# Edge-feature gathers issued between the row gathers of a unit, in the scan of a graph kernel

### What does this kernel compute?

```python
# layer L1: for each edge, in order
messages = mobius_add(x[src], -x[dst])
def body(out, em):
    m, idx = em
    return (out.at[idx].set(mobius_add(out[idx], m)), None)
total, _ = jax.lax.scan(body, out0, (messages, dst))
...
# layer L3: the sum of edge features
agg = jax.ops.segment_sum(edge_attr, receivers, num_segments=x.shape[0])
h = jax.nn.relu(jnp.concatenate([x, agg], axis=-1) @ W1 + b1)
x_new = h @ W2 + b2
```

### What does the change do?

GpSimd no longer issues all four ranks of a unit and then the edge gathers. It issues ranks 0 and 1, waits for the offsets and for TensorE to have added the last edge features, then issues the edge gathers of tiles 0 and 1, the rows of rank 2, the edge gathers of tiles 2 and 3, the rows of rank 3, and the edge gather of tile 4.

```diff
                         def body(g, u, n, w, in_):
-                            gather_unit(pool, u, n, m_tab, slot, rows, slots_in, rows_in, rows_free, marker)
-                            pool.wait_ge(offsets, u + 1)
-                            pool.wait_ge(added, u + 1)
-                            pool.sem_inc(marker, 1)
-                            for k in range(n):
-                                pool.indirect_dma_start(attr[k][:].rearrange("p r d -> p (r d)"), None, flat(edge_attr),
-                                                        bass.IndirectOffsetOnAxis(ap=offs[:, k:k + 1], axis=0)
-                                                        ).then_inc(attr_in[k], 16)
+                            for q in range(RB):
+                                gather_rank(pool, u, n, q, m_tab, slot, rows, slots_in, rows_in, rows_free, marker)
+                                if q == 1:
+                                    pool.wait_ge(offsets, u + 1)
+                                    pool.wait_ge(added, u + 1)
+                                    pool.sem_inc(marker, 1)
+                                for k in {1: (0, 1), 2: (2, 3), 3: (4,)}.get(q, ()):
+                                    if k < n:
+                                        pool.indirect_dma_start(attr[k][:].rearrange("p r d -> p (r d)"), None,
+                                                                flat(edge_attr),
+                                                                bass.IndirectOffsetOnAxis(ap=offs[:, k:k + 1], axis=0)
+                                                                ).then_inc(attr_in[k], 16)
```

### What did one profiled run look like?

How to read it: one execution, slowest core, us unless ns; L and a number is a source line. 1 busy time by engine, 2 the same in 40 slices (tenths; PEclk the granted TensorE clock), 3 DMA queues, 4 the chain that set the end, 5 groups by cost and what they waited for, 6 DMA issues and landing times. The chain is left out here.

```text
span 2994.6 us, 30117 instructions
## 1 busy us (share of the span) xinstructions
PE 977.2 (33%) x4790; PEld 644.1 (22%) x4790; DVE 1993.6 (67%) x10679; ACT 856.7 (29%) x1524; POOL 1306.8 (44%) x1467
## 2 busy tenths in 40 slices
PE   1105666689840232133233232310000000027644
PEld 1102333345520122122222221210000000013324
DVE  7946666633543788888989898745545544557765
ACT  0507999930000233143333333001111111100002
POOL 2030101123006775477777773157577777710003
PEclk9755777789975555555556555765555555558877
DMA  1000111134532333233353344134434454455520
GB/s 36 1 3 36 55 55 56 55 110 144 196 88 39 77 80 67 52 80 80 91 79 76 79 90 42 56 119 115 91 101 117 117 103 108 117 112 166 165 71 26
DMA packets 160212, 250.60 MB, mean 84 GB/s; under 512 B 93843, under 2 KB 111962, under 8 KB 160108
## 3 DMA queue, kind: packets, MB, share of 16 engines
q0 software_dynamic: 55072, 116.41, 19.0%
q1 hardware_dynamic: 79468, 93.74, 10.0%
q10 hardware_dynamic: 25568, 39.33, 3.7%
HBM read 179.03 MB, written 70.37 MB: 83 GB/s over the span
## 5 line engine op out<-in xcount | busy, mean ns | idle before, releaser
L1135 POOL DMA_INDIRECT rows<-m_tab,slot x502 | 483.4, 963 | 215.9 <-issue 207.6
L1135 POOL DMA_INDIRECT pair<-t_tab,slot x492 | 480.2, 976 | 186.6 <-issue 142.3
L1237 PE MATMUL acc<-attr,ident 128*128 128x128 f32 x984 | 234.4, 429 | 626.7 <-ACT attr L1258 626.7
L822 ACT ACTIVATE adj<-win_ps 128x550 bf16<-128x550 f32 x200 | 360.3, 2246 | 41.5 <-PE win_ps L787 41.5
L640 PE MATMUL sum_ps<-split,adj 128*128 128x384 bf16 x1875 | 355.9, 357 | 22.3 <-DVEq L651 12.0
L1237 PEld LDWEIGHTS acc<-attr,ident 128*128 128x128 f32 x984 | 213.0, 326 | 648.0 <-ACT attr L1258 647.9
L1250 ACT ACTIVATE us<-O,ab 128x128 f32<-128x128 f32 x492 | 155.7, 390 | 564.8 <-DVEq L1381 564.8
L1163 PE MATMUL acc<-zeros,ident 128*128 128x512 f32 x30 | 22.8, 856 | 714.3 <-issue 714.3
L640 PEld LDWEIGHTS sum_ps<-split,adj 128*128 128x128 bf16 x1875 | 199.9, 107 | 176.2 <-issue 72.8
L866 DVE TENSOR_SCALAR lo_hot<-iota_k,edge_col 128x128 bf16<-128x128 f16 x600 | 149.1, 248 | 111.7 <-PE win_ps L787 105.7
L1773 DVE COPY small<-pair 128x40 f32<-128x40 f32 (+1 forms) x54 | 10.8, 200 | 297.2 <-DMA pair<-t_tab,slot 293.3
(11 more groups left out here) (350 smaller groups left out, 2836.3 us busy)
## 6 DMA issues: line engine op xcount, KB each, us to landing
adj<-adj_tab SPq DMA_DIRECT2D x42, 800.0 KB, 4.3
kept_rows<-keep ACTq DMA_DIRECT2D x50, 640.0 KB
kept<-kept_rows SPq DMA_DIRECT2D x48, 640.0 KB, 5.3
adj_tab<-adj SPq DMA_DIRECT2D x25, 800.0 KB, 3.3
rows<-m_tab,slot POOLq DMA_INDIRECT x502
pair<-t_tab,slot POOLq DMA_INDIRECT x492, 2.6
kept_scores<-small ACTq DMA_DIRECT2D x50, 40.0 KB
attr<-in_edge_attr_dram,offs POOLq DMA_INDIRECT x123, 3.7
```

The costliest lines, as they stand in the source:

```text
L822: act.activation(adj[t % TILES][:, :, at:at + n * width].rearrange("p h (j d) -> p j d h", j=n), win_ps[:, q % 2, first:first + n, 0:width ...
L1135: pool.indirect_dma_start(rows[q][:, k, :], None, table, bass.IndirectOffsetOnAxis(ap=slot[q][:, k:k + 1], axis=0)).then_inc(rows_in[q], 16)
L1237: mm = pe.matmul(acc[:, g % 2, k * P:(k + 1) * P], ident[:], attr[k][:, r, :], start=False, stop=False, skip_group_check=True)
```

### What were the times without the change?

| | |
|---|---|
| time, median of 3 runs | 2999.35 us (2996.02 to 3000.36) |
| time of the profiled execution | 2996.35 us |
| its span | 2994.6 us |
| stretch of the scan, 978 to 1850 us | 872 us |
| in it VectorE busy | 768.28 us |
| in it GpSimd busy, with 625 gathers | 602.23 us |
| in it TensorE busy, granted clock | 242.11 us, 0.55 |
| in it ScalarE busy | 304.49 us |
| row gathers of the scan, mean duration | 502, 963 ns |
| edge gathers, mean duration | 123, 968 ns |
| runs of `reads` (one a unit) | 27 |

### Faster or slower?

The edit cost 8.7% of the run time.

The changed kernel took 3262.28 us (median of 4 runs, 3252.05 to 3264.72) against 2999.84 us of the kernel before, run beside it. The ratio is 1.0871, with a 95% interval of 1.0846 to 1.0897: 262 us slower.

A forecast was written before the change was run, and what follows sets the result against it. VectorE and GpSimd were taken to run almost level in the scan, with a moved wait stalling VectorE: about 10.5 us per full unit, 252 + 12 = 264 us, of which 252 was taken, giving 3251 us, range 3200 to 3290.

The forecast's parts named there:

- The change moves a wait, not work: In the scan: nothing moves off VectorE or GpSimd; gathers of ranks 2 and 3 come to stand behind GpSimd's offsets wait.
- Rank 2 is wanted 1 us after the offsets' release reaches GpSimd: In a full unit: two edge and five row gathers start first, rows land about 1434.1, wanted 1424.13; stall 10 us.
- that alternative, worth 23 us: For rows landing in the scan: if landing counts from the gather issue's start, the 264 us sum is some 23 us less.
- Rank 3 adds 1.5 us: In a full unit: rank 3 follows seven gathers, 8.75 us, later against 7.2 us of VectorE's work; another 1.5 us.
- A lone unit: 3 of the scan's 27 units are lone ones; each stalls some 4 us, 12 us in the sum.
- The waits for rows of the kernel before, 1 us a unit, go away: In each full unit: today's waits of 1 us or so are subtracted, leaving a gain in time of about 10.5 us.
- The sum of 264 us: Over the scan: 252 us from 24 full units plus 12 us from 3 lone ones; 252 us was taken.
- The other side: In the scan: GpSimd usually so late that offsets wait for it; nothing stalls, 27.8 us saved, 2972 us; chance faster 0.02.
- the one unit that the prediction looked at: The full unit in the scan where GpSimd sits idle until offsets come and starts the first edge gather at 1423.08.

### Why was the prediction right?

The prediction was 3251 us within 3200 to 3290; measured were 3262.28 us, against 2999.84 us before. **Main cause of the outcome: GpSimd's wait for the offsets of the edge features was moved ahead of the row gathers of ranks 2 and 3, while VectorE needs rank 2 only 1 us after that wait ends.** VectorE's waiting for rows in the scan rose from 27.8 to 296.0 us, by 268 us, and the span by 267.5 us. With the wait alone moved behind rank 1 and no edge gather interleaved, the kernel was already 222 us slower than the kernel before (ratio 1.0744). With the edge gathers interleaved but no such wait (they fetched into unused tiles, and the sum of edge features was left out), VectorE's waiting for rows was 29.7 us and the kernel took 3030 us; with the wait put back into that same kernel it took 3280 us, in one run.

Point by point:

- *The change moves a wait, not work.* Right, though the prediction calls the offsets those of the next unit: by the code, VectorE computes them in rank 0 of the unit whose edge gathers use them. The engines execute as many instructions and VectorE's busy time is 1986 us after and 1994 us before.
- *Rank 2 is wanted 1 us after the offsets' release reaches GpSimd, so it stalls by seven gathers and a landing, 10 us.* Right in mechanism, about 1 us too long in the plain case: 9.1 us is the mean of 18 of the 24 full units. The prediction let the 2.6 us of landing run from the end of the last gather; they run from its start (begun at 1599.82, rows used from 1602.49, 2.67 us later). It named that alternative, worth 23 us. The other six units waited 10.5 to 12.4 us, as their rows were used only 4.1 to 5.9 us after the last gather began, which the prediction did not foresee. So the total was 230.4 us where 240 were reckoned. Five of the six are the last full unit of their group; why the rows land later there stays open.
- *Rank 3 adds 1.5 us.* 38.3 us over 24 units, 1.6 us each: right.
- *A lone unit (one tile instead of five) stalls some 4 us.* 3.3, 3.7 and 3.8 us: near, though the prediction gave no working for it.
- *The waits for rows of the kernel before, 1 us a unit, go away.* Only in part: of 27.8 us, 16.6 us were left besides ranks 2 and 3 and the lone units, 9.2 us of them at the start of the scan. So 11 us went where 24 were reckoned.
- *The sum of 264 us, of which 252 were taken.* The time rose by 262 us, and the waits for rows by 268 us. That 264 lies so near is in part luck: rank 2 was reckoned 10 us too high, which is 23 us for the landing less 13 us for the six longer waits, and the waits that go away 13 us too high the other way. The step down from 264 to 252, half of the doubt about the landing, was therefore not needed, and it is why the forecast was low.
- *The other side: if GpSimd were so late that offsets wait for it, 2972 us.* It did not happen: GpSimd waited for the offsets in all 27 units, 317.4 us together. Nor could it be read from the one unit that the prediction looked at, one of only 6 of 27 in which GpSimd waited for the offsets before the change. The rest of that trace decides it: the first edge gather began at most 7.1 us after the offsets were computed, and the wait was moved ahead by ten gathers, 12.5 us.

That a latency of this size stands behind a gather's issue is no peculiarity of this kernel: the Trainium skill, "DMA: Bandwidth & Descriptors", section "Anatomy of one DMA — SWDGE (gpsimd) path", gives about 2.0 us of fixed cost to a transfer issued from GpSimd, most of it the confirmation that the last byte has landed. The median of 2.6 us for these row gathers agrees in order of size, and the measured value is what the sum uses.

An estimate of the size can be read from three placements of the same wait in this kernel. Count the gathers from the release to the last of the rank, at 1.25 us each, and take off 7.2 us for each further rank that VectorE can work through first. With the wait behind rank 1 and seven gathers to the last of rank 2, this gives 8.75 us, and the stall was 9.1 us in a plain unit. With five gathers it gives 6.25 us, and the stall was 6.6 us. With the wait behind rank 2 and ten gathers to the last of rank 3, it gives 12.5 - 7.2 = 5.3 us, and the stall was 5.5 us, the mean of the 18 plain units. The landing of about 2.6 us, from the start of the last gather, is nearly made up for by that gather's own 1.25 us and the 1 us that VectorE still had.

### What carries over to other kernels?

On an engine that issues in order, a wait belongs behind everything that is needed sooner than what the wait is for. Before moving work forward in such a queue, look up when its semaphore is released and when the consumer asks for what would then stand behind it; here 1 us lay between the two, and seven gathers of 1.25 us had to fit in. Where the consumer also produces what is waited for, the lost time comes back in every pass, as nobody can run ahead.

### What did the runs show of the hardware that was not expected?

In the two kernels whose edge gathers fetched into unused tiles, one without the wait for the offsets and one with it, VectorE paused at the start of four passes of one group's loop. The pauses were 22.2 us in all without the wait and 17.7 us with it, and the profile shows no engine or transfer that VectorE could have waited for. The instruction queue of the same runs carried more. Queue, kind, packets, MB and share of 16 engines, after the change:

```profile
q14 instruction: 72, 0.59, 0.1%
```

with unused edge gathers and without the wait:

```profile
q14 instruction: 92, 0.75, 0.1%
```

and in the same kernel with the wait put back:

```profile
q14 instruction: 93, 0.76, 0.1%
```

These kernels had seven more VectorE instructions ahead of the loops, which moves the loops in the program. Some twenty more packets and four passes with pauses would go together with instructions being loaded anew in each pass, but no run isolates this. The Trainium skill, "Runtime: NRT & Kernel Launch", section "Instruction fetch mechanics", says that a taken branch to a place outside the window of instructions held makes the engine wait for a transfer of that page; the pauses and the packets here agree with it. The pauses are a caution for reading small differences: the kernel with unused edge gathers and no wait took 26 us more than the kernel before, and its waits for rows grew by only 2 us (29.7 against 27.8 us), so those 26 us are not the price of the order of its gathers.
